# First loop of a four-engine kernel: the same operations per engine, in a new order

### What is the reference?

```python
x = x + _L0_xattn_ref(ctx_1024, _layernorm(x), wq, wk, wv)
x = x + _L0_attn_ref(_layernorm(x), W_in, b_in, W_gate, b_gate, W_out, b_out, A_log, B_mat, C_mat, D_vec)
...
# _L0_attn_ref
gate = sigmoid(x @ W_gate.T + b_gate)
x_proj, delta_proj = split(x @ W_in.T + b_in, 2)
delta = relu(delta_proj)
h = h * exp(A * d_t) + (x_t * d_t) * B_mat      # scan over t, 16 states
y_t = h @ c0
return gate * (y + x_proj * D_vec) @ W_out.T + b_out
...
# _L1_xattn_ref: the keys and what is summed over them
k = relu(ctx @ Wk + bk) + EPS;  k = k / sp
k = k ** 3 / norm(k ** 3) * norm(k)
ks = k.sum(axis=2);  kv = einsum('bhjc,bhjd->bhcd', k, v)
```

### Which lines change?

Every operation stays on its engine and keeps its operands; the lists are put in a new order on TensorE, ScalarE, GpSimd and VectorE. Some operations move over the border of a step, so the loops run one step longer. `pe_keys` now waits for its own input block. In one ring of the steady loop, the order on TensorE and ScalarE is as follows (the number behind an operation is the batch of the block, or the pair of states; T is a transpose).

The core of the diff:

```diff
--- before.py
+++ after.py
+++ after.py
@@ -573,6 +573,7 @@
 
     def pe_keys(pe, G, b):
         N = G * GB + b
+        pe.wait_ge(S["cT_in"][G % 2], 16 * (G // 2 + 1))
         if N >= 2:
             pe.wait_ge(S["kf_ready"], N - 1)
...
 
     def pe_step(pe, G):
+        A, C, J, Z, g, sc = at(G - 1)
+        if A is not None:
+            pe_keys(pe, A, 3)
+        if C is not None:
+            pe_sums(pe, C)
+        if A is not None:
+            pe_gram(pe, A, 0)
         A, C, J, Z, g, sc = at(G)
         if A is not None:
             pe_scores(pe, A)
-            if A == 0:
-                v["left"].products(pe)
-            if A == 1:
-                v["left"].turns(pe)
-            pe_keys(pe, A, 0)
-        A, C, J, Z, g, sc = at(G - 1)
-        if g == 0 and 2 <= sc <= NS:
-            pe_out(pe, sc - 2, 1)
-        A, C, J, Z, g, sc = at(G)
         if C is not None:
             pe.wait_ge(S["lnh_ready"], C + 1)
             if C:
@@ -682,13 +681,15 @@
                 last = pe.transpose(ps_m[:, dc * P:(dc + 1) * P], lnh[:, dc * P:(dc + 1) * P], ident[:, :])
             last.then_inc(S["hT_full"], 1)
         A, C, J, Z, g, sc = at(G - 1)
+        if g == 0 and 2 <= sc <= NS:
+            pe_out(pe, sc - 2, 1)
+        A, C, J, Z, g, sc = at(G)
+        if A is not None:
+            pe_keys(pe, A, 0)
         if J is not None:
-            pe_states(pe, J, 0)
-        A, C, J, Z, g, sc = at(G)
+            pe_project(pe, "delta", J)
         if C is not None:
             pe_gram(pe, C, 1)
-        if J is not None:
-            pe_project(pe, "delta", J)
         if A is not None:
             pe.wait_ge(S["p_ready"], A + 1)
             if A:
@@ -720,8 +721,13 @@
             last.then_inc(S["oT_full"], 1)
         if J is not None:
             pe_project(pe, "gate", J)
-        if A is not None:
-            pe_keys(pe, A, 2)
+        A, C, J, Z, g, sc = at(G + 1)
+        if A is not None:
+            if A == 0:
+                v["left"].products(pe)
+        A, C, J, Z, g, sc = at(G)
+        if J is not None:
+            pe_states(pe, J, 0)
         if C is not None:
             pe_gram(pe, C, 3)
         if A is not None:
@@ -729,20 +735,21 @@
             for dc in range(DC):
                 last = pe.matmul(ps_m[:, D:2 * D], oT[:, dc, :], wv[:, dc, :], start=(dc == 0), stop=(dc == DC - 1))
             last.then_inc(S["o_full"], 1)
+        A, C, J, Z, g, sc = at(G + 1)
+        if A is not None:
+            if A == 1:
+                v["left"].turns(pe)
+        A, C, J, Z, g, sc = at(G)
         if g == SG - 1 and sc < NS - 1:
             pe_queries(pe, sc + 1, 0)
-        if A is not None:
-            pe_keys(pe, A, 3)
         if g == 0 and 2 <= sc <= NS:
             pe_out(pe, sc - 2, 0)
+        if A is not None:
+            pe_keys(pe, A, 2)
+        if g == SG - 1 and sc < NS - 1:
+            pe_queries(pe, sc + 1, 1)
         if C is not None:
             pe_finish(pe, C)
-        if g == SG - 1 and sc < NS - 1:
-            pe_queries(pe, sc + 1, 1)
-        if A is not None:
-            pe_gram(pe, A, 0)
-        if C is not None:
-            pe_sums(pe, C)
 
...
 
     def act_step(act, G):
         A, C, J, Z, g, sc = at(G - 1)
+        if A is not None:
+            act_gram(act, A, 0)
         if J is not None:
             act_weigh(act, J, 4)
         A, C, J, Z, g, sc = at(G)
-        if C is not None:
-            act.wait_ge(S["hT_full"], C + 1)
-            act.activation(hT[C // SG % 2][:, :, C % SG * P:(C % SG + 1) * P], b3(ps_m[:, 0:D], DC),
-                           ACT.Copy).then_inc(S["hT_ready"], 1)
         if A is not None:
             act.wait_ge(S["negm_ready"], A + 1)
             if A:
@@ -830,14 +835,14 @@
                 act.wait_ge(S["pT_full"], A)
             act.activation(pr[:, :], ps_s[:, 0:L], ACT.Exp, bias=negm[:, 0:1], scale=rstd0[:, 0:1],
                            accum_out=rsum[:, 0:1]).then_inc(S["p_ready"], 1)
-            if A == 0:
-                v["left"].squares(act)
+        A, C, J, Z, g, sc = at(G - 1)
+        if A is not None:
+            act_square(act, A, 2, False)
+        A, C, J, Z, g, sc = at(G)
+        if Z is not None:
+            act_decay(act, Z, 7)
         if C is not None:
             act_square(act, C, 3, False)
-        if Z is not None:
-            act_decay(act, Z, 7)
-        if A is not None:
-            act_square(act, A, 0, True)
         if J is not None:
             act.wait_ge(S["pj_full"], filled("delta", J))
             if J >= 2:
@@ -850,22 +855,25 @@
             act_gram(act, C, 1)
             act_normalise(act, C, 1)
         if A is not None:
-            act_square(act, A, 0, False)
+            act_square(act, A, 0, True)
         if J is not None:
+            act_decay(act, J, 0)
             act.wait_ge(S["pj_full"], filled("x", J))
             act.wait_ge(S["pj_dve"], dve_took("x", J))
             if J:
                 act.wait_ge(S["pacc_done"], NSUM * (J - 1) + 1)
             act.activation(dx[:, :], ps_p, ACT.Identity, bias=db_x[:, J % CB:J % CB + 1],
                            scale=d_vec[:, J % CB:J % CB + 1]).then_inc(S["pj_act"], 1)
-            act_decay(act, J, 0)
-        if A is not None:
-            act_square(act, A, 1, True)
+            act_decay(act, J, 1)
         if C is not None:
             act_gram(act, C, 2)
+        if A is not None:
+            act_square(act, A, 1, True)
         if J is not None:
-            act_decay(act, J, 1)
             act_decay(act, J, 2)
+        if A is not None:
+            act_square(act, A, 0, False)
+        if J is not None:
             act.wait_ge(S["pj_full"], filled("gate", J))
             if J:
                 act.wait_ge(S["yg_ready"], J)
@@ -873,35 +881,43 @@
         if A is not None:
             act_square(act, A, 1, False)
         if J is not None:
+            act_weigh(act, J, 1)
             act_decay(act, J, 3)
-            act_weigh(act, J, 1)
         if C is not None:
             act_gram(act, C, 3)
-        if A is not None:
-            act_normalise(act, A, 0)
         if g == SG - 1 and sc < NS - 1:
             act_query(act, sc + 1, 0)
+        A, C, J, Z, g, sc = at(G + 1)
+        if A is not None:
+            if A == 0:
+                v["left"].squares(act)
+        A, C, J, Z, g, sc = at(G)
         if J is not None:
             act_decay(act, J, 4)
             act_weigh(act, J, 2)
-            act_decay(act, J, 5)
+            act_weigh(act, J, 3)
+        if A is not None:
+            act_normalise(act, A, 0)
         if g == SG - 1 and sc < NS - 1:
             act_query(act, sc + 1, 1)
         if A is not None:
             act_square(act, A, 2, True)
         if J is not None:
-            act_weigh(act, J, 3)
-        if A is not None:
-            act_gram(act, A, 0)
+            act_decay(act, J, 5)
+        if A is not None:
             act.wait_ge(S["nbias_ready"], A + 1)
             if A:
                 act.wait_ge(S["hT_full"], A)
             act.activation(lnh[:, :], xcur[A % 2][:, :], ACT.Identity, bias=nbias[:, 0:1],
                            scale=rstd1[:, 0:1]).then_inc(S["lnh_ready"], 1)
-            act_square(act, A, 2, False)
             act_square(act, A, 3, True)
         if J is not None:
             act_decay(act, J, 6)
+        A, C, J, Z, g, sc = at(G + 1)
+        if C is not None:
+            act.wait_ge(S["hT_full"], C + 1)
+            act.activation(hT[C // SG % 2][:, :, C % SG * P:(C % SG + 1) * P], b3(ps_m[:, 0:D], DC),
+                           ACT.Copy).then_inc(S["hT_ready"], 1)
 
...
             sums = ps_m[:, 0:D].rearrange("p (c b k) -> p b c k", c=DC, b=GB)[:, :, :, 0]
             ks = ks_all[:, C * GB:(C + 1) * GB, :]
             dve.tensor_tensor(ks, ks, sums, ALU.add).then_inc(S["ks_added"], 1)
+        if A is not None and A + 1 < NG:
+            dve_stats0(dve, A + 1)
         A, C, J, Z, g, sc = at(G)
+        if Z is not None:
+            dve_weigh_first(dve, Z)
         if A is not None:
             dve.wait_ge(S["s_full"], A + 1)
             dve.tensor_reduce(mx[:, :], ps_s[:, 0:L], AX_X, ALU.max, negate=True).then_inc(S["mx_ready"], 1)
```

More of the change, by code:

```diff
@@ L755, in act_decay @@
     def act_decay(act, J, q):
-        if q == 0:
+        if q < 2:
             act.wait_ge(S["pj_act"], act_took("delta", J))
@@ L860, in act_step @@
                            scale=d_vec[:, J % CB:J % CB + 1]).then_inc(S["pj_act"], 1)
-            act_decay(act, J, 0)
+            act_decay(act, J, 1)
+        if C is not None:
+            act_gram(act, C, 2)
         if A is not None:
             act_square(act, A, 1, True)
-        if C is not None:
-            act_gram(act, C, 2)
         if J is not None:
-            act_decay(act, J, 1)
             act_decay(act, J, 2)
+        if A is not None:
+            act_square(act, A, 0, False)
+        if J is not None:
             act.wait_ge(S["pj_full"], filled("gate", J))
```

(71 more changed lines are left out.)

### What does the profiler show before the change?

The page is one execution under the profiler, slowest core; times in us unless marked ns, Lnnn a source line. Parts: engine busy times, 40 slices in busy tenths (PEclk is TensorE's granted clock), DMA queues, the critical chain, the costliest instruction groups (busy, mean ns, idle before and its releaser), DMA issues. The chain is left out here.

```text
span 1792.2 us, 41870 instructions
## 1 busy us (share of the span) xinstructions
PE 1626.6 (91%) x13936; PEld 1117.8 (62%) x13967; DVE 1510.3 (84%) x2798; ACT 1498.2 (84%) x3471; POOL 1204.1 (67%) x1430
## 2 busy tenths in 40 slices
PE   7999999999999999999999853779999999999974
PEld 4666566565665666566565521557777777777752
DVE  5439999999999999999999999556888888888853
ACT  4569999999999999999999968136888888888864
POOL 2537767677676776767767654177888888878752
PEclk9999999999999999999999966898999999999976
DMA  9413122122231321223122130000000000000000
GB/s 261 133 63 118 54 85 99 54 101 83 72 111 54 107 77 60 100 77 107 54 68 81 48 117 0 15 12 8 17 18 12 17 15 15 15 15 15 12 7 13
DMA packets 54227, 107.11 MB, mean 60 GB/s; under 512 B 8401, under 2 KB 30929, under 8 KB 49233
## 3 DMA queue, kind: packets, MB, share of 16 engines
q1 hardware_dynamic: 54096, 105.51, 18.0%
HBM read 96.97 MB, written 8.52 MB: 59 GB/s over the span
## 5 line engine op out<-in xcount | busy, mean ns | idle before, releaser
L761 ACT ACTIVATE abuf<-delta,cols 128x496 f32<-128x496 f32 x512 | 331.2, 705 | 4.1 <-DVE yac L1024 3.0
L931 POOL TENSOR_TENSOR yac<-yac,gP 128x1024 f32<-128x1024 f32 x128 | 302.8, 2365 | 33.3 <-ACT gP L770 31.7
L1024 DVE TENSOR_TENSOR_SCAN gP<-abuf,ps_s 128x512 f32<-128x512 f32 x256 | 296.3, 1201 | 0.4 <-POOL yac L931 0.4
L582 PE MATMUL ps_kv<-w_k,cT 128*128 128x256 f32 x1024 | 255.4, 392 | 0.0
L594 PE MATMUL ps_kv<-kcube,cx 128*128 128x256 f32 x1024 | 249.3, 386 | 0.6 <-ACT kcube L801 0.5
L651 PE MATMUL ps_kv<-hT,w_pT 128*128 128x512 f32 x384 | 190.9, 621 | 45.3 <-ACT delta L846 35.9
L921 POOL TENSOR_TENSOR kcube<-kcube,ksq 128x512 f32<-128x512 f32 x128 | 166.1, 1298 | 93.7 <-ACT ksq L783 93.7
L594 PEld LDWEIGHTS ps_kv<-kcube,cx 128*128 128x128 f32 x1024 | 190.5, 191 | 58.9 <-issue 28.7
L582 PEld LDWEIGHTS ps_kv<-w_k,cT 128*128 128x128 f32 x1024 | 184.1, 190 | 49.1 <-issue 29.2
L770 ACT ACTIVATE gP<-gP,cols 128x512 f32<-128x512 f32 x256 | 170.2, 717 | 0.0
L911 POOL TENSOR_TENSOR rat<-s,roots 128x8 f32<-128x8 f32 x64 | 105.9, 1655 | 93.8 <-ACT junk L790 93.8
(11 more groups left out here) (327 smaller groups left out, 4056.0 us busy)
## 6 DMA issues: line engine op xcount, KB each, us to landing
cT<-in_h_ctxT SPq DMA_DIRECT2D x32, 1028.0 KB, 7.4
cx<-in_ctx SPq DMA_DIRECT2D x32, 1024.0 KB, 5.4
xT<-in_h_xT SPq DMA_DIRECT2D x8, 512.0 KB, 3.7
xcur<-in_x SPq DMA_DIRECT2D x32, 128.0 KB, 2.1
left_n<-in_ctx SPq DMA_DIRECT2D x128, 32.0 KB, 1.9
x_mid<-xb SPq DMA_DIRECT2D x16, 256.0 KB, 2.4
x_c<-x_mid SPq DMA_DIRECT2D x32, 128.0 KB, 2.0
out<-y SPq DMA_DIRECT2D x32, 128.0 KB, 1.7
```

The source lines that it names most:

```text
L582: last = pe.matmul(bank[:, j * D:(j + 1) * D], cT[G % 2][:, b, dc, j * P:(j + 1) * P], w_k[:, dc, :], start=False, stop=(dc == DC - 1), sk ...
L761: act.activation(abuf[q % 2][:, i, :].rearrange("p (b t) -> p b t", t=T)[:, :, 1:T], delta[J % 2][:, :].rearrange("p (b t) -> p b t", t=T) ...
L931: pool.tensor_tensor(yac[:, :, :], yac[:, :, :], pool_home(q)[:, :, :], ALU.add).then_inc(S["pacc_done"], 1)
L1024: dve.tensor_tensor_scan(dst[:, i, :], abuf[q % 2][:, i, :], ps_u[:, :], 0.0, ALU.mult, ALU.add).then_inc(S["scan_done"], 1)
```

### How fast was the old version?

| what | value |
|---|---|
| time, median of 3 runs | 1790.47 us (1788.71 to 1791.09) |
| span of the profiled execution | 1792.2 us |
| busy share of the span: TensorE, VectorE, ScalarE, GpSimd | 91%, 84%, 84%, 67% |
| scans on VectorE (three of the page's groups, 448 of 512 scans) | 519.4 us busy |
| decays on ScalarE | 331.2 us busy in 512 instructions |
| key products on TensorE, without the bias | 255.4 us busy in 1024 instructions |

### What did the forecast say?

Three engines bound the first loop, so only idle time can be won, at most TensorE's 24 us. A gain of 15 us, less 4 us for filling and draining, gives 11 us less: 1779 us, range 1757 to 1799 us.

### Did it help?

New time over old: 1.0044, so close to no change.

| | before | after |
|---|---|---|
| time, median of 6 runs each | 1790.78 us | 1798.97 us |
| ratio to before | 1 | 1.0044 (95% interval 1.0032 to 1.0056) |
| span of the profiled execution | 1792.2 us | 1797.1 us |
| first to last delta eviction | 121.0 to 1091.2 us, 970.2 | 120.3 to 1094.9 us, 974.6 |

The account below looks back on a forecast made before the run.

Parts of the forecast that it names:

- the change adds and removes no work: Whole first loop: same work in a new order, so at most the busiest engine's idle time can be won.
- The gain from the order: First loop: about half of 1.14 us of TensorE waits kept, 0.55 us a step over 27 full steps, 15 us less.
- the idle time of TensorE as the fullest engine: First loop: TensorE idle only 5 us in 200, or 24 us over 970 us, which bounds the gain.
- ScalarE's eviction of delta: TensorE's 0.69 us wait in one step; delta goes ahead of gram 1, giving its eviction one more product to hide behind.
- VectorE's copy of the key sums: TensorE's 0.45 us wait in one step; a key product between finish and sums gives VectorE time for the copy.
- VectorE's copy pT: TensorE's 0.33 us wait in one step, expected to stay because a scan and two weighings stand before the copy.
- Filling and draining the pipeline: Ends of the first loop: new border crossings give back perhaps 4 us of the gain.
- a ring through ScalarE's copy hT: End of ScalarE's step, behind a late TensorE transpose: 0.5 us longer, 13 us over 27 steps, 1804 us; slower overall 0.29.

### Why was the prediction wrong?

The forecast was 11 us less, 1779 us; the kernel became 8.2 us slower, 1798.97 us. The main cause of the measured outcome: three VectorE operations with both tensor inputs in SBUF (the gating of yg, and the two additions to kv_all, the sum of the key-value products) were moved, or had GpSimd's work moved, so that they meet GpSimd operations that are under way, and are held until those end. Their busy time over the loop grew by 43.0 us (gating of yg 680 to 1331 ns, additions to kv_all 433 to 843 and 342 to 730 ns). Where such held time (what an operation takes beyond its free length) was taken away from the new order again, each us of it took 0.61 to 0.73 us off the loop, the time from the first to the last eviction of delta. By these figures the 43 us cost an estimated 26 to 31 us, more than the order gains. The shortest proof is one operand: with the gating's first input read from PSUM instead of SBUF (so from other data), and nothing else changed, it took 678 ns at the same place and the kernel 1785.4 us instead of 1798.97, while the same edit in the kernel before changed nothing (1789.31 us, ratio 0.9999). In the other direction, with only the two additions put at their new places in the kernel before, it took 1822.43 us, 33.7 us more; there the additions took 1174 and 882 ns, and a part of the loss can be their place alone.

The Trainium skill, in "SBUF — State Buffer", section "Who interferes with whom", says that a VectorE instruction with two SBUF inputs contends with a GpSimd instruction that reads SBUF, and that the one that issues later is blocked for the whole of the other, not slowed down. The traces agree: the held operations ended 0.14 to 0.18 us (128x128) and 0.54 to 0.55 us (128x512) after GpSimd's, in 84 of 84 cases in the kernel after, and scans, with one input in PSUM, kept their 1.20 us.

Point by point:

- The prediction took it that "the change adds and removes no work", so that a new order acts on idle time alone. This is the step that failed: held time, a term of 43 us, was put at nothing. The instructions are the same, but their durations are not a property of the list: VectorE's busy time in two stretches of 200 us rose from 189.9 and 191.9 to 196.2 and 197.3 us. The trace of the kernel before held the hint, in the first addition's mean of 433 ns against 342 for its twin; it took 1.13 us once and near 0.63 in six other steps, each time with GpSimd under way.
- The gain from the order was forecast as 15 us in 27 steps, and a gain of that size is there where held time is small. With the held time cut from 46.0 to 16.9 us by other places for the two additions and for ScalarE's squares of one key, the loop took 953.4 us against 970.2 before and the kernel 1777.48 us. That is close to the forecast of 1779 us, but of another kernel: the change as made was 1798.97 us. In it the loss took the gain, and 4.4 us of loop more.
- The gain was bounded by the idle time of TensorE as the fullest engine, 5 us in 200 or 24 us in all. In the kernel after that engine was another: TensorE's idle time grew to 6.3 and 7.5 us while VectorE's fell to 3.8 and 2.7. The range did not keep to the bound either, as its lower end of 1757 us is 33 us less.
- TensorE was to wait less for ScalarE's eviction of delta: right. It waited 11.9 us for it before and 0.8 us after (150 to 1050 us), 0.4 us a step.
- TensorE was to wait less for VectorE's copy of the key sums, with a key product put ahead of it: wrong, the wait stayed (9.6 and 11.4 us).
- TensorE's wait for VectorE's copy pT (the transposed softmax weights) was to stay, and grew from 4.7 to 12.2 us. In VectorE's new list the first addition stands ahead of that copy, and it took 0.5 us more than its free time on average. With the additions and the squares moved, and 16.9 us held in place of 46.0, a wait for pT is no longer among TensorE's seven largest.
- Filling and draining the pipeline was to give back 4 us: about nothing (the first delta eviction at 121.0 and 120.3 us, and 33.1 and 32.8 us from the last to the end of the last gating).
- The rival named for a slower end was a ring through ScalarE's copy hT that is 0.5 us longer a step, 1804 us: its time came near, its cause did not. ScalarE waited 3.8 us for the transpose ahead of hT before and not at all after. TensorE waited once for hT, 1.8 us.

What stays open is how the 21.2 us of loop between the kernel after and the one with the additions and the squares moved divide between the waits on TensorE and ScalarE that the held operations caused, VectorE's own time and the new places themselves. The hold by itself is shown with one operand for the gating (13.6 us), not for the additions.

### What carries over to other kernels?

A new order of the same operations changes which of them meet. Before an order is judged, list VectorE's operations with two SBUF inputs and look what GpSimd does at their new places; put them where GpSimd waits for something, or let one input come from PSUM. And when an engine's busy time rises with the same instructions, compare mean durations by line first: the time that an operation is held stands as busy. Idle time does not tell of it, and the view of waits shows only the engines that wait behind it.

### What did the runs show of the hardware that was not expected?

- How little an operation has to be to cost much. An addition of 128x128, 0.34 us when free, took up to 2.19 us in the kernel after, as it waited for GpSimd's additions of 128x1024 (2.36 us each) to end.
- Moving one operation out of the way can hand the meeting to its neighbour, as GpSimd is busy for 143 of 200 us: with the two additions put behind the first scans and behind the gating, GpSimd's cubing of a key held the gating in 6 steps and the second addition in 21 (mean 1085 ns); with ScalarE's squares for it earlier as well, so that it began sooner, it held the first addition in 21 (1061 ns in the median).
- It works both ways: in the kernel after, a GpSimd cube that began during a two-input VectorE operation took 1.58 us against 1.28. Over the loop its mean rose from 1276 to 1360 ns.
- Starts that lie close do not tell who is held. With only the two additions at those other places, the cube's record starts 0.02 to 0.06 us ahead of the gating's in 14 steps, and yet the gating took 0.68 us and the cube 1.84 to 1.87; where the cube was 0.75 us ahead, the gating took 1.43 us.
